# Second-layer attention: row sums inverted once per head by way of DRAM, outputs normalized and maxima made into rows on GpSimd

## The chip, the core and the metric

The kernel runs on one core of one Trainium2 chip. The metric is the device time of one execution in microseconds (us). The engines named here are TensorE (PE in the profile, PEld for its weight loads), VectorE (DVE), ScalarE (ACT), GpSimd (POOL) and SyncE (SP), whose queue issues the DMAs of this stage.

## What is computed

Two layers over an input of 2 batches x 1024 rows x 512 columns; the change lies in the second layer's attention:

```
xn = layernorm(x)
q, k = rope(xn @ Wq), rope(xn @ Wk)      # 32 query heads, 8 key heads, 16 columns each
scores = q k^T / 4, causal
ctx = softmax(scores) @ v                # each key head serves 4 query heads
x = x + (ctx @ Wo) * silu(ffn(xn))
```

## The kernel before

For each of the 2 batches the first layer runs, then the second. The second layer's attention goes through 8 groups g, one per key head with its 4 query heads; two groups make a pair n = g // 2, and the 128 rows of one slice of `ctxT` hold the 8 heads of a pair. In a group there are two query pairs p (heads 0-1 and 2-3), since two heads of 64 stacked rows share the 128 rows of an operand.

The softmax needs each query's maximum first. So scores are computed twice. `q_scores` (L921) has queries on the partitions; VectorE takes each row's maximum from PSUM (`maximum`, L1555 and L1558) through a ring of 4 banks. `max_rows` (L1561 to L1571, VectorE) then joins the halves of a maximum (L1566) and writes it, negated and split in a high and a low part, as two more columns of the stacked queries `q_st` (L1568, L1570). These are transposed a second time (T2) so that `k_scores` (L930), with keys on the partitions, yields scores less the maximum. ScalarE takes the exponential (L1206) into `p1`, GpSimd masks the diagonal blocks (`mask_diagonal`, L635), and `pv1` (L952) multiplies with the values, which carry 16 columns of ones beside the 16 of the head: PSUM then holds for each head 16 rows of output and 16 equal rows of the sum of exponentials.

The order is written out by hand. A group has 12 steps c, one per chunk of keys and queries: 4 of the first half of the queries, 8 of the second. In step c the TensorE issues k-scores of step c + 2, interleaved with q-scores of a later query pair (`qm_turn`: p = 1 of group g + 1 in the first six steps, p = 0 of group g + 2 in the last six), then one half of a transpose out of the table `X_STEP` (K: stacked keys; T1: queries; T2: queries with their maxima), then `pv1` of step c. The engines follow the same table in their own loops, and semaphores tie them. Transposes of kind T1 share VectorE's ring, those of kinds K and T2 share ScalarE's ring of 3 banks with the k-scores. GpSimd's loop goes over the chunks with a diagonal, c = 0 to 3 and 8 to 11, and builds stacked keys and queries of later groups in between (L603 to L627).

After steps 3 and 11 ScalarE copies one half of the queries' output out of PSUM into `o_st` (`out_evac`, L1212). SyncE then moves it with 8 DMAs per half: for each of the 4 heads 16 rows into `ctxT` (L491) and 16 rows of sums into `sumT` (L493). Once both groups of a pair are moved, VectorE divides (`divide_half`, L1573 to L1580): a reciprocal of 128 x 512 (L1577) and a product (L1579) for each half. It does that for pair n in steps 3 and 4 of group 2n + 2, and for the last pair behind all groups. At the end `ctxT` is multiplied with Wo (L1013), and VectorE forms the output.

Of the kernel before, what the change touches and what calls it, by code (L numbers as in the profile page):

```python
# [7 lines left out]
F = mybir.dt.float32  # L8
# [6 lines left out]
P = 128  # L15
B, S, E = 2, 1024, 512
NT = S // P
# [23 lines left out]
def build(nc, a, out):  # L41

    ctx = ExitStack()
    with ctx:
# [32 lines left out]
        g0_dram = nc.dram_tensor("g0_scratch", [B * S, E], F, kind="Internal").ap()  # L77
        weff_dram = nc.dram_tensor("weff_scratch", [P, EC * E], F, kind="Internal").ap()
# [78 lines left out]
        with phd:  # L157
# [27 lines left out]
            nm1 = sbuf(phd, "nm1", [P, 2, 2, 2, NT])  # L185
            junk = sbuf(phd, "junk", [P, 4, 512], BF)
# [21 lines left out]
            "km_psum", "km_exp", "p_masked", "v1_ones", "pv1_psum", "pv1_evac", "o_moved0", "o_moved1", "ctx_ready", "y_psum", "y_ready", "y_stored0", "y_stored1",  # L208
# [144 lines left out]
        X_STEP = {0: ("T2", 1, 0, 0), 1: ("T2", 1, 0, 1), 2: ("K", 2, 0, 0), 3: ("K", 2, 0, 1), 4: ("T1", 2, 0, 0),  # L353
# [20 lines left out]
        def ring_orders():  # L374
# [15 lines left out]
            return {x: n for n, x in enumerate(kr)}, {x: n for n, x in enumerate(qr)}  # L390

# [7 lines left out]
        def _(sp):  # L399
# [22 lines left out]
            for b in range(B):  # L422
# [60 lines left out]
                for g in range(NQ1):  # L483
                    for half in range(2):
                        sp.wait_ge(s["pv1_evac"], ONE + 2 * NQ1 * b + 2 * g + half + 1)
                        cols = slice(512 * half, 512 * half + 512)
                        if half == 0 and g % 2 == 0:
                            sp.wait_ge(s["ctx_ready"], ONE + NQ1 * b + max(g - 2, 0))
                        for j in range(GQ):
# [15 lines left out]
        def _(pool):  # L505
# [26 lines left out]
            for b in range(B):  # L532
# [105 lines left out]

                for t in range(NT):
# [11 lines left out]
                whole = slice(0, NT)  # L651
                pool.wait_ge(s["km_psum"], NKR * b + K_RING["T2", 0, 1, 1] + 1)
# [3 lines left out]
                for g in range(NQ1):  # L656
                    for c in DIAG:
# [361 lines left out]
        def _(act):  # L1019
# [12 lines left out]
            for b in range(B):  # L1032
# [175 lines left out]
                def out_evac(g, half):  # L1208

                    act.wait_ge(s["pv1_psum"], P0 + 2 * g + half + 1)  # L1210
                    act.wait_ge(s[f"o_moved{half}"], ONE + 16 * 2 * GQ * (NQ1 * b + g))
# [22 lines left out]
        def _(dve):  # L1234
# [50 lines left out]
            for b in range(B):  # L1285
# [253 lines left out]
                Q1 = NQR * b  # L1539
# [46 lines left out]
                for g in range(NQ1):  # L1586
                    for c in range(CH):
                        q = qm_turn(g, c)
                        if q:
                            for e in range(q[2], q[2] + GQ):  # L1590
                                maximum(q[0], q[1], e)
                            if q[2] + GQ == 2 * CH:
                                max_rows(q[0], q[1])
# [89 lines left out]
```

## Time and profile before

| | us |
|---|---|
| median of 3 runs | 3752.68 |
| lowest and highest run | 3749.0, 3753.74 |
| the profiled execution, its own time | 3759.33 |
| its span, first to last instruction | 3757.4 |
| TensorE, VectorE, ScalarE, GpSimd busy | 3510.9, 2637.6, 1862.0, 1285.0 |

A line of the windows view has the stretch, its length, then the busy time (and number of instructions) of PE, PEld, DVE, ACT and POOL in it, the granted TensorE clock as a share of 2.4 GHz, the share of the DMA engines and GB/s. The timeline gives instructions in order: start, duration, engine, line, operation, tiles, and in brackets the idle time of that engine just before, with what ended it. SPq is the queue on which SyncE issues DMAs.

### The profile page before, as it was taken

How to read it: one execution, taken by the hardware profiler on the slowest of the kernel's cores; microseconds unless marked ns; L12 is line 12 of the kernel's file. 1: busy time of each engine (PE TensorE's matmuls, PEld its weight loads, DVE VectorE, ACT ScalarE, POOL GpSimd, SP SyncE). 2: the span in 40 equal slices, each digit the busy share in tenths (PEclk: the TensorE clock that was granted, in tenths of full speed). 3: DMA queues.
4: the chain of work that ended last, by engine and by line, in shares of the span. 5: the costliest groups of instructions: out<-in, count | busy, mean ns of one | idle time of the engine just before them, and what ended most of it. 6: DMA issues, size and time to landing. Idle time of an engine off the chain costs nothing.

```text
span 3757.4 us, 57955 instructions
## 1 busy us (share of the span) xinstructions
PE 3510.9 (93%) x21648; PEld 2789.5 (74%) x21648; DVE 2637.6 (70%) x4921; ACT 1862.0 (50%) x3820; POOL 1285.0 (34%) x1321
## 2 busy tenths in 40 slices
PE   6899999999999997988988999999999999978889
PEld 5688888888888886644367888888888888865443
DVE  5677767677776776788366777776677767768882
ACT  1455555555555552366414555555555555514663
POOL 2543343434434312232134343433434343032220
PEclk8999999999999998789679999999999999987896
DMA  4211110111111010000022110111111010100001
GB/s 151 71 29 37 26 40 21 43 30 34 34 30 40 18 57 31 15 14 16 15 89 68 26 40 24 43 30 31 37 26 40 23 43 23 46 31 18 15 16 33
DMA packets 75576, 136.59 MB, mean 36 GB/s; under 512 B 12963, under 2 KB 13733, under 8 KB 74789
## 3 DMA queue, kind: packets, MB, share of 16 engines
q1 hardware_dynamic: 72932, 127.65, 12.2%
q10 hardware_dynamic: 2368, 5.24, 0.4%
q8 instruction: 176, 2.88, 0.3%
q14 instruction: 100, 0.81, 0.1%
HBM read 73.08 MB, written 9.44 MB: 22 GB/s over the span
## 4 chain that ended last, share of the span: by engine, by line
PE 81%; DVE 7%; issue 4%; ACT 4%; POOL 2%; DMA 1%; POOLq 0%; DVEq 0%; SPq 0%; ACTq 0%
PE psum L228 19%; PE psum L230 19%; PE psum L229 19%; PE psum L800 10%; PE psum L952 5%; PE psum L930 4%; ACT p L1206 2%; PE psum L911 2%; PE psum L789 1%; PE psum L921 1%; DVE sumT L1577 1%; DVE nm L1558 1%; DVE junk L1555 1%; PE psum L1013 1%; DVE probs L1418 1%
## 5 line engine op out<-in xcount | busy, mean ns | idle before, releaser
L1427 DVE TENSOR_TENSOR pT_lo<-psum,pT_hi 128x512 fp32r<-128x512 f32 (+1 forms) x1024 | 589.9, 617 | 477.4 <-ACT pT_hi L1132 477.4
L1123 ACT ACTIVATE probs<-psum,stat 128x896 f32<-128x896 f32 x512 | 518.6, 1013 | 333.1 <-DVE stat L1410 331.3
L1132 ACT ACTIVATE pT_hi<-psum 128x512 fp32r<-128x512 f32 (+1 forms) x1024 | 501.3, 544 | 317.0 <-PE psum L800 307.2
L1410 DVE TENSOR_REDUCE stat<-psum 128x1 f32<-128x896 f32 x512 | 552.4, 1079 | 2.5 <-PE psum L230 2.3
L228 PE MATMUL psum<-pT_hi,v_lo 128*128 128x256 f32 x1792 | 500.5, 279 | 3.9 <-issue 3.7
L1418 DVE TENSOR_SCALAR probs<-probs,stat 128x896 f32<-128x896 f32 x512 | 491.2, 959 | 18.2
L230 PE MATMUL psum<-pT_hi,v_hi 128*128 128x256 f32 x1792 | 501.1, 280 | 0.0
L229 PE MATMUL psum<-pT_lo,v_hi 128*128 128x256 f32 x1792 | 498.6, 278 | 0.0
L800 PE MATMUL psum<-ident,probs 128*128 128x128 f32 x3584 | 475.8, 273 | 0.3
L228 PE MATMUL psum<-kT_hi,qT_lo 128*128 128x512 f32 (+1 forms) x1024 | 459.9, 449 | 6.9 <-ACT probs L1123 6.9
L563 POOL TENSOR_TENSOR qT_lo<-q_f,qT_hi 128x512 fp32r<-128x512 f32 x128 | 172.2, 1345 | 849.7 <-ACT qT_hi L1067 849.7
L800 PEld LDWEIGHTS psum<-ident,probs 128*128 128x128 f32 x3584 | 408.4, 140 | 19.9 <-issue 0.6
L1206 ACT ACTIVATE p<-psum 128x512 f32<-128x512 f32 (+3 forms) x768 | 324.8, 502 | 197.7 <-PE psum L930 195.7
L230 PE MATMUL psum<-kT_hi,qT_hi 128*128 128x512 f32 (+1 forms) x1024 | 375.8, 367 | 0.0
L229 PE MATMUL psum<-kT_lo,qT_hi 128*128 128x512 f32 (+1 forms) x1024 | 371.8, 363 | 0.0
L228 PEld LDWEIGHTS psum<-pT_hi,v_lo 128*128 128x128 f32 x1792 | 337.5, 188 | 12.9 <-issue 8.0
L229 PEld LDWEIGHTS psum<-pT_lo,v_hi 128*128 128x128 f32 x1792 | 336.3, 188 | 4.9
L230 PEld LDWEIGHTS psum<-pT_hi,v_hi 128*128 128x128 f32 x1792 | 338.1, 189 | 0.0
L930 PEld LDWEIGHTS psum<-qTb,kT 64*128 64x128 f32 x768 | 139.2, 216 | 266.5 <-ACT p L1206 141.7
L930 PE MATMUL psum<-qTb,kT 64*128 64x512 f32 (+3 forms) x768 | 277.1, 458 | 40.4 <-ACT p L1206 35.4
L921 PE MATMUL psum<-kT,qTa 64*128 64x512 f32 (+3 forms) x768 | 261.9, 463 | 9.1 <-DVE nm L1558 3.9
L553 POOL TENSOR_TENSOR q_f<-raw,cosT 128x512 f32<-128x512 f32 x128 | 204.4, 1597 | 179.9 <-ACT raw L1061 170.5
(234 smaller groups left out, 7216.6 us busy)
## 6 DMA issues: line engine op xcount, KB each, us to landing
swp<-raw SPq DMA_DIRECT2D x320, 128.0 KB, 2.3
w_st<-in_wq SPq DMA_DIRECT2D x64, 256.0 KB, 2.6
w_st<-in_wo SPq DMA_DIRECT2D x64, 256.0 KB, 2.6
pr_x<-in_x SPq DMA_DIRECT2D x1, 4096.0 KB, 14.0
xn<-in_x ACTq DMA_DIRECT2D x2, 2048.0 KB, 9.4
w_st<-in_wk SPq DMA_DIRECT2D x16, 256.0 KB, 2.6
w_st<-in_wv SPq DMA_DIRECT2D x16, 256.0 KB, 2.6
g_scratch<-xn SPq DMA_DIRECT2D x2, 2048.0 KB, 8.6
```

The costliest lines, as they stand in the source:

```text
L228: pe.matmul(dst, ll, rh, start=start, stop=False)
L229: pe.matmul(dst, lh, rl, start=False, stop=False)
L230: return pe.matmul(dst, lh, rh, start=False, stop=stop)
L800: last = pe.matmul(psum[:, TA + i // 4, (i % 4) * P:(i % 4 + 1) * P], probs[:, t % 3, i * P:(i + 1) * P], ident[:], start=True, stop=True, ...
L921: pe.matmul(psum[:, QM + n % NQM, 0:w], qTa[rows, p, i * P:(i + 1) * P], kT1[rows, g % 3, k0:k0 + w], start=True, stop=True).then_inc(s["q ...
L930: pe.matmul(psum[:, KM + n % NKM, 0:w], kT1[rows, g % 3, i * P:(i + 1) * P], qTb[rows, 2 * (g % 2) + j // 2, q0:q0 + w], start=True, stop= ...
L1123: act.activation(probs[:, t % 3, :], psum[:, 2 * (t % 2):2 * (t % 2) + 2, :] .rearrange("p a n -> p (a n)")[:, 0:KEYS], ACT.Exp, bias=stat ...
L1132: act.activation(pT_hi[:, (t // 2) % 2, 4 * k:4 * k + n, (t % 2) * P:(t % 2 + 1) * P], psum[:, TA + k, 0:n * P].rearrange("p (k n) -> p k ...
L1206: act.activation(p1[:, c % 3, j, 0:w], psum[:, KM + n % NKM, 0:w], ACT.Exp).then_inc(s["km_exp"], 1)
L1410: dve.tensor_reduce(stat[:, 0, t % 4:t % 4 + 1], psum[:, 2 * (t % 2):2 * (t % 2) + 2, :] .rearrange("p a n -> p (a n)")[:, 0:KEYS], AX.X, ...
L1418: dve.tensor_scalar(probs[:, t % 3, :], probs[:, t % 3, :], stat[:, 2, t % 4:t % 4 + 1], None, ALU.mult)\
L1427: dve.tensor_tensor(pT_lo[dst], psum[:, TA + k, 0:n * P].rearrange("p (k n) -> p k n", k=n), pT_hi[dst].bitcast(F), ALU.subtract).then_inc ...
```

## The change

- Two scratch tensors in DRAM, `sums_dram` and `recip_dram`, and two small SBUF tiles: `nmn` (negated maxima) and `rc1` (128 x 64).
- For pairs 0 to 2 (n < NPR = 3) SyncE no longer copies the sums of a head 16 times into `sumT`. Per half and group it moves 4 context blocks, then the 4 rows of sums to DRAM in one DMA. After the second group of a pair it waits until all is moved, loads the pair's 8 x 1024 sums as 128 x 64 into `rc1`, waits for VectorE's reciprocal of them (step 1 of the next group), writes them to DRAM, waits for that, and spreads each head's row over its 16 rows of `sumT` with 8 broadcasting DMAs.
- GpSimd does the products with `ctxT` for those pairs, two of 128 x 512, behind its mask of step 3 of group 2n + 2. The last pair is divided by VectorE as before.
- In `max_rows` VectorE keeps only the join of the halves, and does it after the first maximum of the following query pair. GpSimd does the rest in three operations with drains between them: behind its mask of step 1 (p = 0 of group g + 1) and behind that of step 3 (p = 1). VectorE waits for it before it reuses the buffer of maxima. The low part of the queries, built behind the mask of step 0 before, now comes behind that of step 1.
- `X_STEP`: the transposes K of group g + 2 come at steps 0 and 1, and T2 of group g + 1, p = 0, at steps 2 and 3; before it was the other way round.

```diff
-        X_STEP = {0: ("T2", 1, 0, 0), 1: ("T2", 1, 0, 1), 2: ("K", 2, 0, 0), 3: ("K", 2, 0, 1), 4: ("T1", 2, 0, 0),
+        X_STEP = {0: ("K", 2, 0, 0), 1: ("K", 2, 0, 1), 2: ("T2", 1, 0, 0), 3: ("T2", 1, 0, 1), 4: ("T1", 2, 0, 0),
...
+        NPR = NQ1 // 2 - 1
+        def moved(b, g):
+            a_batch, both = 2 * NPR * (GQ + 1) + 2 * 2 * GQ, 2 * GQ
+            return ONE + 16 * (a_batch * b + (GQ + 1) * min(g, 2 * NPR) + both * max(g - 2 * NPR, 0))
...
@@ SyncE, for each half of group g
                         for j in range(GQ):
                             rows = slice((g % 2) * 64 + j * D1, (g % 2) * 64 + (j + 1) * D1)
-                            sp.dma_start(ctxT[rows, g // 2, cols], o_st[VS * j:VS * j + D1, half, :])\
+                            sp.dma_start(ctxT[rows, n, cols], o_st[VS * j:VS * j + D1, half, :])\
                                 .then_inc(s[f"o_moved{half}"], 16)
-                            sp.dma_start(sumT[rows, (g // 2) % 2, cols], o_st[VS * j + SUM_AT:VS * j + SUM_AT + D1, half, :])\
+                            if n == NPR:
+                                sp.dma_start(sumT[rows, n % 2, cols], o_st[VS * j + SUM_AT:VS * j + SUM_AT + D1, half, :])\
+                                    .then_inc(s[f"o_moved{half}"], 16)
+                        if n < NPR:
+                            sp.dma_start(sums_dram[b, n, GQ * (g % 2):GQ * (g % 2) + GQ, cols], o_st[SUM_AT:P:VS, half, :])\
                                 .then_inc(s[f"o_moved{half}"], 16)
+                    if g % 2 == 1 and n < NPR:
+                        for half in range(2):
+                            sp.wait_ge(s[f"o_moved{half}"], moved(b, g + 1))
+                        need(sp, "recip_out", 16 * (NPR * b + n))
+                        sp.dma_start(rc1[:], sums_dram[b, n, :, :].rearrange("j (a k) -> (j a) k", k=rc1.shape[1]))\
+                            .then_inc(s["sums_in"], 16)
+                        sp.wait_ge(s["recip1"], NPR * b + n + 1)
+                        sp.dma_start(recip_dram[b, n, :, :].rearrange("j (a k) -> (j a) k", k=rc1.shape[1]), rc1[:])\
+                            .then_inc(s["recip_out"], 16)
+                        sp.wait_ge(s["recip_out"], 16 * (NPR * b + n + 1))
+                        for j in range(2 * GQ):
+                            sp.dma_start(sumT[j * D1:(j + 1) * D1, n % 2, :], recip_dram[b, n, j:j + 1, :].partition_broadcast(D1)[:, 0, :])\
+                                .then_inc(s["recip_spread"], 16)
...
@@ GpSimd
+                def max_rows(g, p):
+                    pool.wait_ge(s["nm_max"], P0 + 2 * g + p + 1)
+                    heads = q_st[:, g % 2, :, 2 * p:2 * p + 2, :]
+                    m = nm1[:, p, :, 0, :].rearrange("p h t -> p t h")
+                    pool.drain()
+                    pool.tensor_scalar(nmn[:, p, :, :], m, -1.0, None, ALU.mult)
+                    pool.drain()
+                    pool.tensor_copy(heads[:, :, :, MX], nmn[:, p, :, :])
+                    pool.drain()
+                    pool.tensor_tensor(heads[:, :, :, MX + 1], nmn[:, p, :, :], heads[:, :, :, MX].bitcast(F), ALU.subtract)\
+                        .then_inc(s["nm_ready"], 1)
+                def normalize(n):
+                    pool.wait_ge(s["recip_spread"], 16 * 2 * GQ * (NPR * b + n + 1))
+                    for half in range(2):
+                        cols = slice(512 * half, 512 * half + 512)
+                        pool.tensor_tensor(ctxT[:, n, cols], ctxT[:, n, cols], sumT[:, n % 2, cols], ALU.mult)\
+                            .then_inc(s["ctx_ready"], 1)
...
+                for p in range(2):
+                    max_rows(0, p)
...
-                        if 1 <= g < NQ1 - 2 and c == 0:
+                        if c == 1 and g + 1 < NQ1:
+                            max_rows(g + 1, 0)
+                        if 1 <= g < NQ1 - 2 and c == 1:
                             q_stack_lo(g + 2, whole, True)
+                        if c == 3 and g % 2 == 0 and g > 0:
+                            normalize(g // 2 - 1)
+                        if c == 3 and g + 1 < NQ1:
+                            max_rows(g + 1, 1)
...
@@ VectorE
+                    if e == 0:
+                        need(dve, "nm_ready", P0 + max(2 * (g - 1) + p + 1, 0))
...
                 def max_rows(g, p):
-                    heads = q_st[:, g % 2, :, 2 * p:2 * p + 2, :]
...
+                    dve.wait_ge(s["qm_max"], Q1 + Q_RING["S", g, p, 2 * CH - 1] + 1)
+                    dve.tensor_tensor(nm1[:, p, :, 0, 4:NT], nm1[:, p, :, 0, 4:NT], nm1[:, p, :, 1, 4:NT], ALU.max)\
+                        .then_inc(s["nm_max"], 1)
+                def sum_recip(n):
+                    dve.wait_ge(s["sums_in"], 16 * (NPR * b + n + 1))
+                    dve.reciprocal(rc1[:], rc1[:]).then_inc(s["recip1"], 1)
...
-                        if g % 2 == 0 and g > 0 and c in (3, 4):
-                            divide_half(g // 2 - 1, c - 3)
+                        if g % 2 == 0 and g > 0 and c == 1:
+                            sum_recip(g // 2 - 1)
```

## Rows read from the trace of the kernel before

**Rows 1.** The page: busy time by engine; the granted clock in 40 slices.
```profile
PE 3510.9 (93%) x21648; PEld 2789.5 (74%) x21648; DVE 2637.6 (70%) x4921; ACT 1862.0 (50%) x3820; POOL 1285.0 (34%) x1321
...
PEclk8999999999999998789679999999999999987896
```

**Rows 2.** Windows, batch 0: start, groups 1 to 4, 6, 7; batch 1: groups 2, 4.
```profile
1535.00:1606.62 71.62, 66.06 (x338) 37.27 (x338) 61.19 (x206) 32.53 (x71) 12.99 (x25) 0.69 0.03 11
1606.62:1642.54 35.92, 33.59 (x238) 15.67 (x234) 27.70 (x91) 24.11 (x56) 9.64 (x17) 0.86 0.06 15
1642.54:1682.93 40.39, 34.01 (x238) 15.63 (x234) 35.16 (x95) 24.10 (x56) 9.65 (x17) 0.83 0.06 14
1682.93:1715.65 32.72, 29.56 (x238) 14.24 (x234) 27.51 (x91) 24.09 (x56) 9.65 (x17) 1.00 0.07 18
1715.65:1756.41 40.76, 34.15 (x238) 15.95 (x234) 35.17 (x95) 24.24 (x56) 9.65 (x18) 0.83 0.06 14
1789.12:1827.57 38.45, 34.37 (x192) 14.06 (x188) 23.19 (x61) 23.58 (x54) 5.08 (x8) 0.71 0.06 14
1827.57:1870.20 42.63, 39.97 (x162) 13.82 (x159) 4.05 (x2) 19.98 (x47) 5.07 (x8) 0.54 0.07 17
3500.90:3542.86 41.96, 35.56 (x238) 16.08 (x234) 35.26 (x95) 24.20 (x56) 9.65 (x18) 0.80 0.05 13
3575.57:3615.44 39.87, 32.66 (x238) 15.38 (x234) 35.15 (x95) 24.11 (x56) 9.65 (x18) 0.87 0.06 14
```

**Rows 3.** Timeline of GpSimd: first diagonal mask of group 4, batch 0.
```profile
1715.65 0.63 POOL L635 TENSOR_SCALAR_AFFINE_SELECT p<-p 128x512 f32<-128x512 f32 x1 [1.38 <-ACT p L1206]
```

**Rows 4.** Timeline of VectorE, group 4: maxima into rows, third step, first division.
```profile
1717.62 0.17 DVE L1566 TENSOR_TENSOR nm<-nm 128x8 f32<-128x8 f32 x1
...
1718.68 1.28 DVE L1558 TENSOR_REDUCE nm<-psum 128x1 f32<-128x512 f32 x2
...
1723.42 1.29 DVE L1558 TENSOR_REDUCE nm<-psum 128x1 f32<-128x512 f32 x2
...
1727.75 3.35 DVE L1577 RECIPROCAL sumT<-sumT 128x512 f32<-128x512 f32 x1
1731.17 0.69 DVE L1579 TENSOR_TENSOR ctxT<-ctxT,sumT 128x512 f32<-128x512 f32 x1
```

**Rows 5.** Timeline of TensorE in group 2: transposes behind the two halves of the division.
```profile
1659.41 0.75 PE L911 MATMUL psum<-ident_r,q_st 128*128 128x128 f32 x4 [2.35 <-DVE nm L1555]
...
1665.94 0.75 PE L911 MATMUL psum<-ident_r,q_st 128*128 128x128 f32 x4 [1.73 <-DVE nm L1555]
```

**Rows 6.** Timeline of the SP queue: moves of group 3's second half.
```profile
1718.27 0.51 SPq L491 DMA_DIRECT2D ctxT<-o_st  x1
1718.83 0.58 SPq L493 DMA_DIRECT2D sumT<-o_st  x1
1719.46 0.58 SPq L491 DMA_DIRECT2D ctxT<-o_st  x1
```

**Rows 7.** DMA issues over the span: KB each, median us from issue to landing.
```profile
sumT<-o_st SPq DMA_DIRECT2D x128, 32.0 KB, 2.0
out<-y_sb SPq DMA_DIRECT2D x16, 256.0 KB, 2.0
...
bias_b<-in_bias SPq DMA_DIRECT2D x2, 256.0 KB, 7.9
```

**Rows 8.** Timeline of GpSimd around the start of group 4.
```profile
1710.71 0.13 POOL L606 MEMSET k_st<- 128x32 f32 x1
...
1713.76 0.52 POOL L621 MEMSET q_st<- 128x512 f32 x1
...
1716.45 1.28 POOL L627 TENSOR_TENSOR q_st<-q,q_st 128x512 fp32r<-128x512 f32 x1 [0.17 <-issue]
```

**Rows 9.** Timelines of group 3: VectorE's seventh step; TensorE's transposes of step 7.
```profile
1702.92 1.29 DVE L1558 TENSOR_REDUCE nm<-psum 128x1 f32<-128x512 f32 x2 [0.65 <-PE psum L921]
...
1706.36 0.54 PE L911 MATMUL psum<-ident_r,q_st 128*128 128x128 f32 x4
```

More of the change, by code:

```diff
@@ L77, in build @@
         g0_dram = nc.dram_tensor("g0_scratch", [B * S, E], F, kind="Internal").ap()
+        sums_dram = nc.dram_tensor("sums_scratch", [B, KV1 // 2, 2 * GQ, S], F, kind="Internal").ap()
+        recip_dram = nc.dram_tensor("recip_scratch", [B, KV1 // 2, 2 * GQ, S], F, kind="Internal").ap()
         weff_dram = nc.dram_tensor("weff_scratch", [P, EC * E], F, kind="Internal").ap()
@@ L185, in build @@
             nm1 = sbuf(phd, "nm1", [P, 2, 2, 2, NT])
+            nmn = sbuf(phd, "nmn", [P, 2, NT, 2])
+            rc1 = sbuf(phd, "rc1", [P, 2 * GQ * S // P])
             junk = sbuf(phd, "junk", [P, 4, 512], BF)
@@ L207, in build @@
             "wo1_loaded", "kst_ready", "qst_ready", "qm_psum", "qm_max", "nm_ready",
-            "km_psum", "km_exp", "p_masked", "v1_ones", "pv1_psum", "pv1_evac", "o_moved0", "o_moved1", "ctx_ready", "y_psum", "y_ready", "y_stored0", "y_stored1",
+            "km_psum", "km_exp", "p_masked", "v1_ones", "pv1_psum", "pv1_evac", "o_moved0", "o_moved1", "ctx_ready", "y_psum",
+            "nm_max", "sums_in", "recip1", "recip_out", "recip_spread", "y_ready", "y_stored0", "y_stored1",
         )}
@@ L636, in mask_diagonal @@
                                        pattern=[[0, GQ], [1, P]], channel_multiplier=-1).then_inc(s["p_masked"], 1)
+                Q1, P0 = NQR * b, 2 * NQ1 * b
+                def max_rows(g, p):
[15 more added lines that the diff above has]
+                            .then_inc(s["ctx_ready"], 1)
                 for t in range(NT):
@@ L1210, in out_evac @@
                     act.wait_ge(s["pv1_psum"], P0 + 2 * g + half + 1)
-                    act.wait_ge(s[f"o_moved{half}"], ONE + 16 * 2 * GQ * (NQ1 * b + g))
+                    act.wait_ge(s[f"o_moved{half}"], moved(b, g))
                     act.activation(o_st[:, half, :], psum[:, Y1, :], ACT.Copy).then_inc(s["pv1_evac"], 1)
@@ L1536, in _ @@
                 dve.drain()
-                Q1 = NQR * b
+                Q1, P0 = NQR * b, 2 * NQ1 * b
                 def stack_evac(x):
@@ L1561, in max_rows @@
                 def max_rows(g, p):
-                    heads = q_st[:, g % 2, :, 2 * p:2 * p + 2, :]
-                    m = nm1[:, p, :, 0, :].rearrange("p h t -> p t h")
-                    dve.drain()
-                    dve.tensor_tensor(nm1[:, p, :, 0, 4:NT], nm1[:, p, :, 0, 4:NT], nm1[:, p, :, 1, 4:NT], ALU.max)
-                    dve.drain()
-                    dve.tensor_scalar(heads[:, :, :, MX], m, -1.0, None, ALU.mult)
-                    dve.drain()
-                    dve.scalar_tensor_tensor(heads[:, :, :, MX + 1], m, -1.0, heads[:, :, :, MX].bitcast(F),
-                                             ALU.mult, ALU.subtract).then_inc(s["nm_ready"], 1)
+                    dve.wait_ge(s["qm_max"], Q1 + Q_RING["S", g, p, 2 * CH - 1] + 1)
[4 more added lines that the diff above has]
+                    dve.reciprocal(rc1[:], rc1[:]).then_inc(s["recip1"], 1)
                 def divide_half(n, half):
                     cols = slice(512 * half, 512 * half + 512)
-                    dve.wait_ge(s[f"o_moved{half}"], ONE + 16 * 2 * GQ * (NQ1 * b + 2 * n + 2))
+                    dve.wait_ge(s["ctx_ready"], ONE + NQ1 * b + 2 * n + half)
+                    dve.wait_ge(s[f"o_moved{half}"], moved(b, 2 * n + 2))
                     dve.reciprocal(sumT[:, n % 2, cols], sumT[:, n % 2, cols])
@@ L1584, in _ @@
                         maximum(g, p, e)
-                    max_rows(g, p)
+                        if e == 0 and (g, p) != (0, 0):
+                            max_rows(g - (1 - p), 1 - p)
                 for g in range(NQ1):
@@ L1591, in _ @@
                                 maximum(q[0], q[1], e)
-                            if q[2] + GQ == 2 * CH:
-                                max_rows(q[0], q[1])
+                                if e == 0:
+                                    max_rows(q[0] - (1 - q[1]), 1 - q[1])
+                            if q == (NQ1 - 1, 1, 2 * CH - GQ):
+                                max_rows(NQ1 - 1, 1)
                         x = x_turn(g, c)
```

1 line of the change is left out of this document (added).

## The prediction

> **What bounds the kernel now.** I read the page first, to see which engine is full and at which clock: over the whole span the TensorE is busy 93% of the time, and its granted clock is full except in a few slices, among them the two second-layer attention stages [rows 1]. The change touches only those stages, so I cut each into its head groups with the windows view, from the first diagonal mask of one group to that of the next (the mask of group 4 is the anchor +0 below [rows 3]). The reader is to see that the groups are not alike [rows 2]. Group 3, which divides nothing, takes 32.72 us at clock 1.00. Groups 2 and 4 of batch 0, in which VectorE divides the outputs of the pair before, take 40.39 and 40.76 us at clock 0.83; in batch 1 they take 41.96 and 39.87. VectorE's work in them is 35.2 us against 27.5.
>
> Next, VectorE in order of time shows why [rows 4]. In group 4 the reciprocal takes 3.35 us and the multiply 0.69; each pair of groups has two of each, so 2 x (3.35 + 0.69) = 8.1 us, close to the 7.7 us by which the work differs. The TensorE's timeline of group 2 shows who pays: its transposes wait 2.35 and 1.73 us for VectorE's maxima [rows 5], and the granted clock over that group is 0.83. So VectorE ends last in groups 2 and 4, and the rest of the loss is clock, given back slowly after the stall.
>
> **What the change removes.** Three of a batch's four divisions go, each of two halves; that of the last pair stays on VectorE at the end and costs what it did. VectorE keeps one reciprocal of 128x64 per pair: 64/512 of 3.35 us is 0.42, say 0.5 us. It also loses two of its three small operations per maximum row: from 17.62 to the next reduce at 18.68 they take 1.06 us [rows 4]; the remaining one and its wait cost about 0.2.
>
> **What it adds, link by link, in an even group** (times from the mask +0). The SP queue starts moving the second half of the odd group at 1718.27, which is +2.6 [rows 6]. Issues follow each other by 0.63 us (1718.83 to 1719.46), the first by 0.55. Now four context moves go first and the sums fifth, so the sums are issued at +2.6 + 0.55 + 3 x 0.63 = +5.1. A landing takes 2.0 us from issue, for a move inside SBUF as for a 256 KB write to DRAM [rows 7]. The sums land at +7.1, the reload at +9.2. VectorE, which reaches that point at about +7 (its third step starts at 1723.42, +7.8, and the 1.06 us above are gone), waits some 2 us and is done with the reciprocal at +9.7. The write lands at +11.8; eight broadcasts, the last issued 7 x 0.63 later, land at +18.3. GpSimd multiplies two halves; its two-input 128x512 operation takes 1.28 us [rows 8], so +21. Behind that, on the same engine, stands the row of maxima for the next group. VectorE's first maximum of the seventh step starts at 1702.92 in group 3, +20.0 [rows 9]; with the chain of three small GpSimd operations and drains (bounds: a 128x32 memset, 0.13, and a 128x512 memset, 0.52 [rows 8]; I take 0.35 with its drain, as they have 16 columns) the row is ready at +22. The transposes that need it start at 1706.36, +23.4 [rows 9]. It fits, with 1.4 us to spare.
>
> The 2.5 us that VectorE loses at step 1 are mostly covered: four PSUM banks stand between it and the TensorE, and it has gained 0.85 us before. I price the TensorE's loss at 0.5 us (bounds 0 and 2.5). SP is held by this chain until +16; its next work, half 0 of the even group, needs to be moved only before the same half of the next group, some 33 us after its evacuation, so that costs nothing. GpSimd's own masks of steps 2 and 3 now wait behind the first row of maxima and the low parts of the queries (1.28 us), but GpSimd works only 9.65 us of a group [rows 2]; if that cover went, each microsecond would be one on the products. K before T2 in the transposes gives the row one more step, and T2 at step 2 finds it ready; nothing is counted for it.
>
> **The clock.** Group 1 divides nothing and still took 35.92 us at clock 0.86 [rows 2]. So part of the clock loss may stay: I add 1.0 us to an even group, about a third of group 1's excess of 3.2. The Trainium skill ("TensorE: Matmul & The Clock Gate", Part 1) says that the slow clock is the default and activity lifts it. By that rule alone, with the stalls gone, the even groups would be as group 3, and the sum below 4 us larger; group 1's row speaks against counting on it.
>
> **The sum.** Groups 2 and 4, both batches: 40.39 + 40.76 + 41.96 + 39.87 = 163.0 now; after, 4 x (32.7 + 0.5 + 1.0) = 136.8; gain 26.2. Group 6 takes 38.45 us at clock 0.71: its maxima end half-way, the TensorE then has too little to do and the clock stays down whatever VectorE does, as in group 7 (42.63 us at 0.54) [rows 2]. I take 3.5 us (bounds 0 and 7), 7 for two. The start of the stage, 71.62 us with VectorE busy 61.2 and three rows of maxima in it, gains 1.5 (0 to 2.5), 3 for two. In the other groups the small operations hid behind TensorE work: 2 in all. Together 38 us. The profiled execution took 3759.3 us (span 3757.4), 0.18% above the median 3752.7; I take the sum off the median: **3715 us**.
>
> **Rivals.**
> - *The chain through DRAM is late.* Four landings stand in a row, then GpSimd. The nearest row for a broadcast from DRAM is that of the bias, 7.9 us, though 256 KB and behind other loads [rows 7]. With a landing of 3 us on average everything is 4 us later: the row of maxima comes 2.6 us after the transposes want it, and VectorE waits 4 us at step 1. Even groups of 36.5 us: gain 17 there, 5 elsewhere, 3731 us. For it: none of these transfers is in the trace. Against: the 2.0 us of two unlike moves. The Trainium skill ("DMA: Bandwidth & Descriptors", Anatomy of one DMA) says the fixed 2 us are mostly the write's receipt and can be surprisingly long when DRAM is the target; the write of the output, 2.0 us, does not show it. Chance 0.18.
> - *Slower: GpSimd becomes the bound, at one place,* the multiply in front of the second row of maxima. It decides when the spread of the reciprocals lands later than about +28, that is from a mean landing of some 4.4 us, where the lateness has eaten the 7.7 us won. At 4.7 us the row comes about 9.5 us late, even groups take some 42 us, group 6 loses as well: 3765 us. Chance 0.08.
> - *The change does little:* the stall goes, but even groups fall to group 1's state or the freed time is waited for elsewhere, and the small operations on GpSimd cost what is left: 3749 us, 0.08.
> - *The clock also holds through groups 6 and 7.* Some 60 us per batch run at half clock there; ScalarE's work of 20 of 42.6 us in group 7 shows how far that could shrink. A fifth of it would be 24 us for two batches: 3691 us. Against: nothing in those groups' products changes. Chance 0.06.
>
> **How the numbers follow.** The forecast has 0.60: 3715 us. A measurement of this kernel tells about 0.2%, 7.5 us, from no change. Faster by more: forecast, the late chain and the held clock, 0.84. The same: the little change, 0.08. Slower: 0.08. The range runs from 3699 (the upper ends of the gains: 32.2 in the even groups with clock and stall at their best, 14 in group 6, 5 at the start, 2 in the rest) to 3742 (landings of 3.4 us on average: the row 4.2 us late, even groups of 37.9, 11 us gained there and nothing elsewhere).
>
> **What would show it.** Right: groups 2 and 4 within 33 to 35.5 us at a clock near 1.00; VectorE waiting 1.5 to 3 us in front of a 0.5 us reciprocal of 128x64, at step 1 of groups 2, 4 and 6; GpSimd's two multiplies of 1.3 us ending near +21; no TensorE wait at the transposes of step 7. Wrong: transposes of step 7 waiting for GpSimd; landings well over 2 us in the chain; even groups at 36 us with the clock at 0.85 though no VectorE stall is left; or a GpSimd operation of 128x16 that takes over a microsecond.

## The result, and the profile after

The changed kernel takes **3694.9 us** (median of four runs, 3690.1 to 3702.7) where the kernel before, beside it, takes 3753.2 (3749.0 to 3755.8): ratio 0.9842, with its 95% interval 0.9826 to 0.9859, or 58 us less. The forecast was 3715, and the time lies below the low end of the range, 3699. The profiled execution took 3690.1 us (span 3688.3), 4.8 below its median and the fastest of the four; that of before was 6.1 above its own [rows 1 belong to it]. So the two traces differ by 69 us, and that is the sum which the table has to explain.

The table has the length of each head group in us, from its first diagonal mask to the next group's, as [rows 2]; group 7 counts here up to the end of the last evacuation of its outputs.

| | g0 | g1 | g2 | g3 | g4 | g5 | g6 | g7 |
|---|---|---|---|---|---|---|---|---|
| before, batch 0 | 33.26 | 35.92 | 40.39 | 32.72 | 40.76 | 32.71 | 38.45 | 38.89 |
| before, batch 1 | 33.29 | 34.17 | 41.96 | 32.71 | 39.87 | 32.72 | 38.47 | 38.89 |
| after, batch 0 | 32.87 | 32.21 | 32.21 | 32.20 | 32.61 | 32.22 | 30.18 | 25.67 |
| after, batch 1 | 32.77 | 32.20 | 32.20 | 32.20 | 36.39 | 32.19 | 30.14 | 36.76 |

Groups 2 and 4 of both batches went from 163.0 to 133.4 us (29.6 less), groups 1, 3 and 5 from 201.0 to 193.2 (7.7 less), groups 6 and 7 from 154.7 to 122.8 (32.0 less). With about 1 us in group 0 and the start of the stage that is 70 us, against the 69 between the traces. Nearly half of it comes from the two groups in which the forecast saw 7 us, all of them in group 6.

The page after, busy time by engine and the granted clock in 40 slices, to set beside [rows 1]; VectorE lost 62 us of work, GpSimd gained 39.

```profile
PE 3460.9 (94%) x21648; PEld 2774.5 (75%) x21648; DVE 2575.7 (70%) x4839; ACT 1859.9 (50%) x3820; POOL 1323.7 (36%) x1429
...
PEclk8899999999999998899979999999999999987998
```

The windows of the kernel after, with the columns of [rows 2] (length; busy PE, PEld, DVE, ACT, POOL; granted clock; DMA share; GB/s): batch 0 from the first q-score product of the stage to the end of group 0, groups 1, 2, 4, 6 and 7; then groups 4 and 7 of batch 1.

```profile
1538.10:1608.45 70.35, 66.21 (x338) 37.21 (x338) 59.14 (x198) 31.94 (x69) 15.80 (x37) 0.69 0.02 6
1608.45:1640.66 32.21, 29.39 (x238) 14.12 (x234) 26.34 (x87) 24.09 (x56) 11.00 (x23) 1.00 0.04 9
1640.66:1672.87 32.21, 29.60 (x238) 14.50 (x234) 26.68 (x88) 24.09 (x56) 13.53 (x26) 1.00 0.11 29
1705.07:1737.68 32.61, 29.96 (x238) 14.70 (x234) 26.66 (x88) 24.30 (x56) 13.51 (x25) 1.00 0.11 29
1769.90:1800.08 30.18, 26.35 (x195) 11.59 (x191) 14.38 (x54) 23.07 (x55) 8.95 (x17) 1.00 0.14 33
1800.08:1825.75 25.67, 21.84 (x148) 8.19 (x149) 4.06 (x2) 19.21 (x47) 5.09 (x8) 1.00 0.10 22
3521.13:3557.52 36.39, 34.00 (x238) 16.22 (x234) 26.85 (x88) 24.32 (x56) 13.50 (x26) 0.86 0.10 25
3619.85:3656.61 36.76, 34.14 (x147) 11.39 (x148) 4.05 (x2) 19.67 (x47) 5.12 (x8) 0.55 0.07 15
```

The even groups are now like the odd ones, VectorE's work in them down from 35.2 to 26.7 us, and in batch 0 the clock is full from group 1 on. Group 6 holds it too: 1.00, where before it had 0.71. Group 7 did so in one batch and not in the other: the same products take 25.67 us at 1.00 and 36.76 at 0.55, in one execution. Up to the point where the clock falls in the second, 3.4 us into the group, the longest waits of the TensorE in the two are 0.38 and 0.39 us for ScalarE, so these waits do not tell the two apart. Group 4 of batch 1 shows a dip, 0.86.

The chain through DRAM in group 4 of batch 0, whose first mask (+0) is at 1705.07. First the SP queue, to set beside [rows 6]:

```profile
1707.69 2.40 SPq L504 DMA_DIRECT2D ctxT<-o_st  x4
1710.14 0.52 SPq L510 DMA_DIRECT2D sums_scratch<-o_st  x1
1712.08 0.34 SPq L516 DMA_DIRECT2D rc<-sums_scratch  x1
1714.89 0.34 SPq L519 DMA_DIRECT2D recip_scratch<-rc  x1
1716.37 3.77 SPq L523 DMA_DIRECT2D sumT<-recip_scratch  x8
```

VectorE in the same group, to set beside [rows 4]:

```profile
1714.31 0.55 DVE L1633 RECIPROCAL rc<-rc 128x64 f32<-128x64 f32 x1 [1.64 <-DMA rc<-sums_scratch]
```

GpSimd, to set beside [rows 8]: the three small operations of a row of maxima, the two multiplies, and the first and the last operation of the row behind them.

```profile
1708.36 0.26 POOL L677 TENSOR_SCALAR nmn<-nm 128x16 f32<-128x16 f32 x1 [0.48 <-DVE nm L1627]
1708.75 0.21 POOL L679 CAST q_st<-nmn 128x16 fp32r<-128x16 f32 x1
1709.12 0.24 POOL L681 TENSOR_TENSOR q_st<-nmn,q_st 128x16 fp32r<-128x16 f32 x1
...
1721.95 2.51 POOL L689 TENSOR_TENSOR ctxT<-ctxT,sumT 128x512 f32<-128x512 f32 x2 [9.97 <-DMA sumT<-recip_scratch]
...
1725.97 0.26 POOL L677 TENSOR_SCALAR nmn<-nm 128x16 f32<-128x16 f32 x1 [1.51 <-DVE nm L1627]
...
1726.73 0.24 POOL L681 TENSOR_TENSOR q_st<-nmn,q_st 128x16 fp32r<-128x16 f32 x1 [0.15 <-issue]
```

The TensorE's transposes that take this row, to set beside [rows 9]; they wait for nothing:

```profile
1728.40 0.54 PE L972 MATMUL psum<-ident_r,q_st 128*128 128x128 f32 x4
```

The DMA issues of the span, to set beside [rows 7]: the three kinds that are new (KB each, us to landing).

```profile
sumT<-recip_scratch SPq DMA_DIRECT2D x48, 64.0 KB, 2.2
...
rc<-sums_scratch SPq DMA_DIRECT2D x6, 32.0 KB, 1.8
...
recip_scratch<-rc SPq DMA_DIRECT2D x6, 32.0 KB, 1.5
```

So the chain ran as forecast and a little early. The sums were issued at +5.1 (forecast +5.1), VectorE waited 1.64 us (2), its reciprocal took 0.55 (0.5) and ended at +9.8 (+9.7). The broadcasts were issued 0.47 us apart rather than 0.63 and landed at +16.9 (+18.3); the multiplies ended at +19.4 (+21). The row was ready at +21.9 (+22), 1.4 us before the transposes at +23.3. The three small operations of a row span 1.0 us (1708.36 to 1709.36; forecast three times 0.35). In front of the second row GpSimd waited 1.51 us for VectorE's maxima, so the multiplies have 2.9 us of room.

In group 4 of batch 1, the one with the dip (+0 at 3521.13), the first link is late: the four context moves take SP 3.42 us to issue instead of 2.40, and the sums go out at +6.1. VectorE then waits longer for the reload, and the TensorE for the maxima behind it:

```profile
3530.79 0.55 DVE L1633 RECIPROCAL rc<-rc 128x64 f32<-128x64 f32 x1 [2.08 <-DMA rc<-sums_scratch]
```

```profile
3531.94 0.50 PE L982 MATMUL psum<-kT,qTa 64*128 64x512 f32 x1 [0.50 <-DVE nm L1621]
```

At this place the wait of 1.64 us on VectorE in batch 0 left the TensorE 0.07 us of idle time, and the waits of about 1.0 us in groups 2 left none; so some 1.5 us were covered. The granted clock is 1.00 up to 3534 and 0.50 from 3536 on, and it stays there until about 3545. That the wait of 0.50 us brought the fall, 2.6 us later, fits the trace; no run shows it.

### The profile page after: what moved, and what is told of

It is laid out like the page before. It is cut to its first block, busy times and chain, and to the rows that moved or that the text cites. A ratio compares the mean times of both kernels' runs of the same rounds, so it can differ in the third digit from the quotient of the medians.

```text
span 3688.3 us, 57997 instructions
## 1 busy us (share of the span) xinstructions
PE 3460.9 (94%) x21648; PEld 2774.5 (75%) x21648; DVE 2575.7 (70%) x4839; ACT 1859.9 (50%) x3820; POOL 1323.7 (36%) x1429
## 4 chain that ended last, share of the span: by engine, by line
PE 81%; DVE 6%; ACT 4%; issue 4%; POOL 2%; DMA 2%; POOLq 0%; SPq 0%; DVEq 0%; ACTq 0%
PE psum L233 20%; PE psum L235 19%; PE psum L234 19%; PE psum L861 10%; PE psum L1013 4%; PE psum L991 3%; ACT p L1267 3%; PE psum L972 2%; PE psum L850 1%; PE psum L982 1%; DVE nm L1621 1%; PE psum L1074 1%; DVE junk L1618 1%; DVE probs L1479 1%; DMA swp<-raw 1%
## 5 line engine op out<-in xcount | busy, mean ns | idle before, releaser
L991 PEld LDWEIGHTS psum<-qTb,kT 64*128 64x128 f32 x768 | 127.4, 195 | 235.9 <-ACT p L1267 158.0
L991 PE MATMUL psum<-qTb,kT 64*128 64x512 f32 (+3 forms) x768 | 255.5, 418 | 41.5 <-ACT p L1267 39.0
```

The lines of the kernel that those rows point to most:

```text
L991: pe.matmul(psum[:, KM + n % NKM, 0:w], kT1[rows, g % 3, i * P:(i + 1) * P], qTb[rows, 2 * (g % 2) + j // 2, q0:q0 + w], start=True, stop= ...
```

## The experiments

Two questions stood after the result. Why did group 6 speed up, which the prediction had down as short of work? And which part of the change gives what?

**Why group 6 speeds up.** The trace of before, cut into stretches of 2 us inside group 6, shows the fall that a window over the whole group (0.71) hides. First the windows, then VectorE's reciprocal of the first half, then the TensorE's wait for the maxima that stand behind it:

```profile
1802.00:1804.00 2.00, 1.90 (x11) 0.53 (x11) 2.00 (x1) 1.52 (x4) 0.00 (x0) 1.00 0.14 33
1804.00:1806.00 2.00, 0.58 (x3) 0.50 (x2) 1.93 (x7) 0.60 (x1) 0.00 (x0) 0.75 0.24 56
1806.00:1808.00 2.00, 2.00 (x11) 1.44 (x13) 2.00 (x5) 1.50 (x3) 0.00 (x0) 0.50 0.17 42
```

```profile
1800.66 3.35 DVE L1577 RECIPROCAL sumT<-sumT 128x512 f32<-128x512 f32 x1
```

```profile
1805.44 0.58 PE L921 MATMUL psum<-kT,qTa 64*128 64x256 f32 x1 [1.42 <-DVE nm L1555]
```

The clock is at 1.00 until the products wait for VectorE, and at 0.50 after; it stays there to the end of group 7. The first experiment moves that one division, in the kernel before, behind the point at which VectorE's maxima end (steps 8 and 9 of group 6):

```diff
-                        if g % 2 == 0 and g > 0 and c in (3, 4):
-                            divide_half(g // 2 - 1, c - 3)
+                        at = 8 if g == NQ1 - 2 else 3
+                        if g % 2 == 0 and g > 0 and c in (at, at + 1):
+                            divide_half(g // 2 - 1, c - at)
```

> The kernel before with one thing moved: in group 6 VectorE divides pair 2 in steps 8 and 9, where it has no maxima left, instead of steps 3 and 4. Groups 2 and 4 keep their stalls (40 to 42 us each). Theory A (the clock of groups 6 and 7 fell because the division stalled the TensorE in group 6, and once low nothing there lifts it): the stretch from group 6's first mask to the last output copy, 77.3 us before, takes 56 to 62 us at a clock near 1.00 in both batches; in all 30 to 42 us faster than before, ratio about 0.990. Theory B (the work of groups 6 and 7 is too light to hold the clock, as the prediction had it): the stretch takes 70 to 75 us, at most 10 us faster in all, ratio 0.997 to 1.000.

Measured: 3735.5 us, ratio 0.9950 (0.9934 to 0.9967), 20 us less. Its windows of groups 6 and 7, batch 0:

```profile
1789.74:1819.26 29.52, 25.78 (x195) 10.95 (x191) 23.18 (x61) 23.06 (x55) 5.07 (x9) 1.00 0.08 19
1819.26:1856.05 36.79, 34.17 (x147) 11.40 (x148) 4.05 (x2) 19.67 (x47) 5.07 (x8) 0.55 0.06 15
```

Both theories missed in part, each on one group. Group 6 goes from 38.45 us to 29.52 at full clock by the move of one division, so there the division was the cause. Group 7 still falls, to 0.55, though no product waits for VectorE in it: its one reciprocal, of the last pair's first half, starts at 1839.09, and the clock is down from 1822.7. The gain lies between the two forecasts.

The same from the other side: a kernel in which no division disturbs group 6 (e4, below), and the third pair's division put back at steps 3 and 4.

```diff
-                        if g == NQ1 - 2 and c >= CH // 2:
-                            divide_half((c - CH // 2) // 2, c % 2)
+                        if g == NQ1 - 2 and c in (3, 4):
+                            divide_half(2, c - 3)
+                        if g == NQ1 - 2 and c >= 8:
+                            divide_half((c - 8) // 2, c % 2)
```

> The kernel of the late divisions with one thing put back: VectorE divides pair 2 (reciprocal and multiply, 4.1 us each half) in steps 3 and 4 of group 6, as before the change; pairs 0 and 1 follow in steps 8 to 11. If the division at that place is what makes the clock fall in group 6: groups 6 and 7 take 74 to 78 us instead of 60.3 in both batches, some 30 us slower than the late divisions, 3710 to 3720 us. If, as with the two idle reciprocals, the place matters little: 61 to 66 us, 3688 to 3700 us.

Measured: 3713.0 us, ratio 0.9887 (0.9870 to 0.9903), 27 us more than e4. Group 6 of batch 0 and of batch 1:

```profile
1769.82:1807.68 37.86, 34.26 (x192) 13.46 (x188) 36.54 (x64) 23.36 (x54) 7.21 (x15) 0.73 0.06 14
...
3599.71:3637.66 37.95, 34.36 (x192) 13.57 (x188) 36.63 (x64) 23.47 (x54) 6.99 (x14) 0.73 0.07 15
```

8.3 and 8.4 us more in group 6 than e4's 29.55, near the clock of before (0.71); the other 11 us are group 7's, whose clock falls with it (33.57 and 38.89 us, for 30.8). Groups 6 and 7 together take 71.4 and 76.8 us, where the first theory had 74 to 78 in both. Taken away there and put back here, the division at steps 3 and 4 is what drops group 6's clock. Over all traced kernels it fell in each of the six groups 6 with this division at steps 3 and 4 (before, e3, e9), and in none of the ten in which VectorE divides later (e1, e4, e8, e10, e11).

A third try used the change itself, and stalled VectorE at the same steps by two reciprocals whose results nobody reads (added work, 2 x 3.35 us, and no multiply):

```diff
+                        if g == NQ1 - 2 and c in (3, 4):
+                            dve.reciprocal(y_sb[:, c - 3, :], bias_b[:])
```

> The changed kernel with two reciprocals of 128x512 more on VectorE in steps 3 and 4 of group 6 (3.35 us each, results not used), which puts the old stall back there and nowhere else. Theory (the stall in group 6 makes the clock fall, and what follows in groups 6 and 7 does not lift it): groups 6 and 7 together 74 to 78 us in both batches, as before (77.3), 25 to 40 us slower than the changed kernel, 3715 to 3735 us. Rival (the clock there falls or holds by chance or by the order of the transposes): groups 6 and 7 longer by the stall alone, 3 to 5 us each batch, 3698 to 3708 us.

Measured: 3699.2 us, ratio 0.9859 (0.9839 to 0.9880), no difference from the change. The windows of batch 0: group 6, then three of its stretches of 2 us.

```profile
1768.98:1801.36 32.38, 28.77 (x195) 12.67 (x191) 20.52 (x56) 23.26 (x55) 8.90 (x16) 0.89 0.11 31
...
1778.00:1780.00 2.00, 1.51 (x6) 0.90 (x7) 2.00 (x8) 1.23 (x3) 0.00 (x0) 0.89 0.07 16
1780.00:1782.00 2.00, 2.00 (x19) 1.19 (x17) 2.00 (x9) 1.60 (x4) 0.00 (x0) 0.50 0.30 102
...
1786.00:1788.00 2.00, 1.66 (x16) 1.10 (x16) 2.00 (x7) 1.28 (x3) 1.77 (x2) 0.90 0.23 50
```

VectorE's reload of the sums and the first added reciprocal, and the TensorE's wait between them:

```profile
1777.69 0.55 DVE L1633 RECIPROCAL rc<-rc 128x64 f32<-128x64 f32 x1 [1.60 <-DMA rc<-sums_scratch]
...
1781.60 3.35 DVE L1666 RECIPROCAL y_sb<-bias_b 128x512 f32<-128x512 f32 x1
```

```profile
1778.85 0.49 PE L982 MATMUL psum<-kT,qTa 64*128 64x512 f32 x1 [0.49 <-DVE nm L1621]
```

A miss: group 6 got 2 us longer, in batch 1 too (32.13), not 8. Group 7 took 37.57 us at 0.53 and 32.25 at 0.68. The clock of group 6 falls here before the first added reciprocal, behind a wait of 0.49 us (0.23 in batch 1) for the maxima that the reload had held up, and is back at full by 1788, in the middle of the added work. Behind the added reciprocals the TensorE waits for no maximum. So the edit did not make the stall of before again, and it neither confirms nor refutes the first theory. It does show that a fall inside group 6 is not always kept to its end. Whether the reload's wait made the clock fall is not shown: in the changed kernel the TensorE waits 0.23 and 0.29 us at the same place of group 6, and the clock stays at 1.00. What lets the clock come back here and not in e9 was not tried.

**Which part gives what.** The division's part alone: the rows of maxima back on VectorE right behind a block's last maximum, and the transposes in the order of before. The core of the edit to the changed kernel:

```diff
-        X_STEP = {0: ("K", 2, 0, 0), 1: ("K", 2, 0, 1), 2: ("T2", 1, 0, 0), 3: ("T2", 1, 0, 1), 4: ("T1", 2, 0, 0),
+        X_STEP = {0: ("T2", 1, 0, 0), 1: ("T2", 1, 0, 1), 2: ("K", 2, 0, 0), 3: ("K", 2, 0, 1), 4: ("T1", 2, 0, 0),
...
-                        if c == 1 and g + 1 < NQ1:
-                            max_rows(g + 1, 0)
...
+                    dve.tensor_scalar(heads[:, :, :, MX], m, -1.0, None, ALU.mult)
```

> The changed kernel with the rows of maxima back on VectorE, and the order of transposes and of GpSimd's parts as before: only the division by way of DRAM and GpSimd is left of the change. Theory A: groups 2 and 4 take about 33 us instead of 40 to 42, groups 6 and 7 hold the clock; 50 us or more faster than before, ratio about 0.986. Theory B: groups 2 and 4 as well, but groups 6 and 7 at half clock, some 30 us faster, ratio about 0.992. If the rows on GpSimd carried much of the gain: under 25 us.

Measured: 3709.5 us, ratio 0.9878 (0.9862 to 0.9894). Groups 1, 2 and 6 of batch 0:

```profile
1609.64:1645.54 35.90, 33.58 (x238) 15.66 (x234) 27.68 (x91) 24.11 (x56) 9.64 (x17) 0.86 0.04 8
1645.54:1678.80 33.26, 29.76 (x238) 14.56 (x234) 28.40 (x92) 24.09 (x56) 12.17 (x20) 1.00 0.12 28
...
1777.92:1807.65 29.73, 26.40 (x195) 11.65 (x191) 17.32 (x58) 23.27 (x55) 7.57 (x10) 1.00 0.14 34
```

The other part alone: rows on GpSimd and the new order, the division back on VectorE as before.

```diff
-                        if c == 3 and g % 2 == 0 and g > 0:
-                            normalize(g // 2 - 1)
...
-                        if g % 2 == 0 and g > 0 and c == 1:
-                            sum_recip(g // 2 - 1)
+                        if g % 2 == 0 and g > 0 and c in (3, 4):
+                            divide_half(g // 2 - 1, c - 3)
```

> The kernel before with the rows of maxima on GpSimd and the transposes in the new order, the division on VectorE in steps 3 and 4 as before. Theory A: groups without division 32.2 us instead of 32.7, groups 2 and 4 still 39 to 41, groups 6 and 7 still at half clock; 3 to 8 us faster than before, ratio 0.998 to 0.999. Rival (the new order is what holds the clock): groups 6 and 7 near 56 us, 25 us or more faster.

Measured: 3737.5 us, ratio 0.9960 (0.9946 to 0.9973). Groups 1 and 2 of batch 0:

```profile
1607.33:1639.54 32.21, 29.40 (x238) 14.12 (x234) 26.36 (x87) 24.09 (x56) 10.96 (x23) 1.00 0.08 17
1639.54:1678.99 39.45, 32.43 (x238) 15.18 (x234) 34.01 (x91) 24.08 (x56) 10.96 (x24) 0.91 0.07 15
```

The division's part is worth about 46 us (1.2% of 3753), the rows' part about 15 (0.4%); together 61 against 58. The rows' part gave more than expected, and the windows show where: group 1 has no dip any more (32.21 us at 1.00, where the division's part alone leaves 35.90 at 0.86), groups 3 and 5 are 0.5 us shorter, and groups 2 and 4 on average 1.3. The 7 us in each of groups 2 and 4, and the clock of group 6 (29.73 us here, 31.69 at 0.95 in batch 1), belong to the division.

The order of the transposes, undone alone (the two X_STEP lines above, and nothing else):

> The changed kernel with the transposes in the order of before: T2 of the next group at steps 0 and 1, K at steps 2 and 3. The row that T2 needs is ready on GpSimd at +4.4; the transposes of step 0 would start at about +3.2. If that wait is the TensorE's: 1 to 2 us more in each of groups 0 to 6, 33.2 to 34.2 us a group, 12 to 25 us slower than the changed kernel. If the order has no price: the same within its scatter.

Measured: 3740.2 us, ratio 0.9956 (0.9942 to 0.9971): 45 us lost against the change, more than expected. The transposes then stand at step 0 and wait for the row from GpSimd; the TensorE's line, and the windows of groups 2 and 3:

```profile
1688.72 0.72 PE L972 MATMUL psum<-ident_r,q_st 128*128 128x128 f32 x4 [0.99 <-POOL q_st L681]
```

```profile
1649.79:1684.32 34.53, 30.69 (x238) 14.68 (x234) 26.65 (x88) 24.04 (x56) 13.50 (x25) 0.95 0.10 27
1684.32:1721.52 37.20, 33.37 (x238) 15.58 (x234) 26.52 (x87) 24.17 (x56) 11.01 (x24) 0.86 0.04 8
```

With a wait of 1 us a group got 2 to 5 us longer (groups 0 and 1 up to 6), the clock below 1.00 in both shown. So the reordering is no trimming: with the rows on GpSimd and the old order the kernel is 31 us slower than with the division's part alone (3740 against 3709), and with the new order 15 faster.

**How near the bound on GpSimd is.** Behind the two multiplies, five more of the same shape whose results nobody reads (added work):

```diff
+                            for k in range(5):
+                                pool.drain()
+                                pool.tensor_tensor(y_sb[:, 1, :], bias_b[:], bias_b[:], ALU.mult)
```

> The changed kernel with five multiplies of 128x512 and drains more on GpSimd behind the two that normalize (6.7 us, results not used), in groups 2, 4 and 6: GpSimd's multiplies end at +26 instead of +19.4, so the row of maxima is ready at about +27 and the transposes of step 7, wanted at +23.3, wait some 4 us. If the row behind the multiplies decides, as the rival on GpSimd had it: groups 2 and 4 take 36 to 39 us, groups 6 and 7 lose the clock, 20 to 50 us slower than the changed kernel. If there is more cover than the prediction counted: within 5 us of the changed kernel.

Measured: 3737.0 us, ratio 0.9947 (0.9933 to 0.9962). The five took 5.8 us, and the transposes of step 7 wait; the TensorE's line in group 4:

```profile
1735.48 0.72 PE L975 MATMUL psum<-ident_r,q_st 128*128 128x128 f32 x4 [3.22 <-POOL q_st L681]
```

Of 5.8 us the first 2.9 should be free by the room found above, the wait of 3.2 is near what is left. Groups 2 and 4 take 36.1 to 39.5 us, groups 6 and 7 again 76 to 78 together. The bound of the two slower rivals is there, where they had put it; in the change the multiplies are some 3 us away from it.

**A place for the division that needs neither DRAM nor GpSimd.** If the division hurts only while maxima are due, it could stay on VectorE and come after them, at steps 6 to 11 of group 6. That needs four buffers for the sums instead of two. On the kernel before:

```diff
+            sumU = sbuf(phd, "sumU", [P, 2, S])
...
-                        if g % 2 == 0 and g > 0 and c in (3, 4):
-                            divide_half(g // 2 - 1, c - 3)
+                        if g == NQ1 - 2 and c >= CH // 2:
+                            divide_half((c - CH // 2) // 2, c % 2)
```

> The kernel before with the division alone moved: four buffers of sums, pairs 0 to 2 divided by VectorE in steps 6 to 11 of group 6; rows of maxima on VectorE and transposes in the old order, no GpSimd, no DRAM. If the gain is VectorE's time in groups 2, 4 and 6, whoever does the division: groups 2 and 4 take 32.7 us, as group 3, group 6 29.5; 45 us or more faster than before, 3698 to 3710 us, no slower than the division by way of DRAM alone. If the way through DRAM does more than that: 3715 us or more.

Measured: 3703.6 us, ratio 0.9856 (0.9831 to 0.9882). Groups 2, 6 and 7 of batch 0 take 32.71, 29.52 and 37.57 us, the first two at clock 1.00; group 1 keeps its dip, 35.93. This alone gives what the change gives, within the intervals. With the rows on GpSimd and the new order too:

> The changed kernel without the way through DRAM: sums are copied 16 times as before, into four buffers, and VectorE divides pairs 0 to 2 in steps 6 to 11 of group 6, where it is idle; GpSimd multiplies nothing. Theory A (only VectorE's time beside the maxima counted): the same as the changed kernel within its scatter, 3688 to 3703 us, all groups 32.2. If VectorE's wait for the sums at step 1 (1.6 us) costs TensorE time: 3 to 8 us faster than the changed kernel. If the sixteen more DMAs of a pair delay something: slower than it.

Measured: 3686.2 us, ratio 0.9825 (0.9808 to 0.9841). Its interval overlaps the change's: not told apart from it. Groups 1 to 5 take 32.2 us without exception, in both batches. That one execution does not show the dip in group 4 to be gone with the way through DRAM: e9, whose groups 0 to 5 run the same instructions, has one in batch 0, and there no product waited for VectorE before the clock fell.

```profile
1701.78:1737.62 35.84, 33.53 (x238) 15.63 (x234) 26.61 (x87) 24.12 (x56) 10.96 (x23) 0.86 0.07 16
```

Groups 6 and 7 of batch 0 in e4:

```profile
1771.75:1801.30 29.55, 25.77 (x195) 10.99 (x191) 26.59 (x60) 22.84 (x55) 6.98 (x14) 1.00 0.08 18
1801.30:1832.09 30.79, 27.83 (x148) 9.71 (x149) 15.54 (x8) 19.54 (x47) 5.08 (x8) 0.72 0.08 18
```

**Group 7.** No product waits for VectorE there, and its clock still falls, now to 0.72. One explanation left is that its products alone are too few or too light to hold the clock, though in batch 0 of the changed kernel they held it. To test that, e4 with work added: from step 6 of group 6 on, two products per step whose results nobody reads, in two banks of VectorE's ring, which the q-scores no longer need.

```diff
+                            elif g >= NQ1 - 2 and j < 2:
+                                if g == NQ1 - 2 and c == CH // 2 and j == 0:
+                                    pe.wait_ge(s["qm_max"], Q1 + NQR)
+                                other = slice(HS * (1 - j % 2), HS * (1 - j % 2) + HS)
+                                pe.matmul(psum[:, QM + 1 + j, :], qTa[other, 0, 0:P], kT1[other, (NQ1 - 1) % 3, 0:512], start=True, stop=True)
```

> The kernel of the late divisions with two more 64x512 matmuls per step for the TensorE in the second half of group 6 and in group 7, beside k-scores of the other half of the rows; their results go to banks that nobody reads. If the light work of groups 6 and 7 makes the clock fall there: it holds, groups 6 and 7 together take 55 to 58 us instead of 60.3 in both batches, 3676 to 3684 us. If the fill only takes time: 61 to 66 us, 3690 us or more.

Measured: **3675.1 us**, ratio 0.9784 (0.9769 to 0.9798), the fastest kernel of the study. Groups 6 and 7 of batch 0:

```profile
1767.41:1796.95 29.54, 26.96 (x206) 11.90 (x203) 26.59 (x60) 22.89 (x55) 6.98 (x14) 1.00 0.08 18
1796.95:1824.87 27.92, 25.94 (x175) 10.17 (x173) 15.34 (x8) 19.36 (x47) 5.08 (x8) 0.94 0.09 20
```

More work made group 7 shorter, 27.92 us for 30.79 (27.93 for 30.78 in batch 1), by the clock: 0.94 for 0.72. That is 5.7 us of the 10.5 by which the two traces differ; 4.3 lie ahead of this stage in batch 0, where the kernels are the same, so not all of the 11 us between the medians is the added work's. With one product a step instead of two (`j < 1`):

> As the kernel with the fill, but one filling matmul per step instead of two. If the clock holds with one as well: groups 6 and 7 together 55.5 to 57.5 us, 3668 to 3677 us. If one is too little: near 60.3 us as without, 3680 to 3690 us.

Measured: 3678.7 us, ratio 0.9790 (0.9775 to 0.9804), not told apart from two, and between the two times expected. Group 7 takes 29.28 us in batch 0 and 31.86 in batch 1, where two gave 27.92 and 27.93 and none 30.79 and 30.78; so one product a step helped in one batch only.

## Why the prediction was wrong, point by point

- **The step that failed** is the term for group 6: "the TensorE then has too little to do and the clock stays down whatever VectorE does, as in group 7". It was put at 3.5 us each with an upper bound of 7. Group 6 gave 8.3 in each batch (38.45 to 30.18, 38.47 to 30.14). In the trace of before its clock falls in the stall behind the division and not earlier, and e1 and e9 show that the division is what makes it fall. The prediction had read one mean, 0.71, over a window in which the clock was 1.00 and then 0.50. It then took the reason that it gave for group 7, too little work (e8 speaks for it there), for that of group 6. Right in it is that the clock, once down, stayed down to the end of group 7.
- **Group 7**, put at nothing with that reason, gave 13.2 and 2.1. The 2.1 come from a group 7 that starts at full clock. The other 11.1 of batch 0 are luck as far as is known: the same products fell to 0.55 in batch 1.
- **The rival with the held clock** had 3691 us and a chance of 0.06. Its time is near the measured one, in part by that luck. It was right for group 6 and for one group 7 of two, and the chance was far too small for a case whose ground could have been read from the trace of before. The low end of the range is also mis-added: its own terms are 34.2, 14, 5 and 2, which give 3697.5 and not 3699; the measured time lies below both.
- **Groups 2 and 4**: right in mechanism, 34.2 us forecast for each, and 32.2 to 32.6 measured in three, 36.4 in the fourth; the gain 29.6 for 26.2. None lies within the 33 to 35.5 us that was to show it. The 1.0 us for a clock that stays down was not needed in three, and the 0.5 us at the reciprocal's wait is not seen in them either: a wait of 1.64 us on VectorE left the group within 0.4 us of group 3. In the fourth the TensorE did wait 0.50 us there, and the fall of the clock behind it makes the rest of 4.2 us: 36 us at 0.86, the length and clock that were to be a sign of being wrong, but with a wait for VectorE left in it. The Trainium skill ("TensorE: Matmul & The Clock Gate", Part 1) says that the slow clock is the default and activity lifts it. By that rule the even groups would be as group 3; three of four agree, 32.2 to 32.6 us at 1.00 beside group 3's 32.20.
- **Groups 1, 3 and 5**: 2 us forecast, 7.7 measured. Groups 3 and 5 gave the 2; the other 5.7 are group 1's dip, which was used as a sign that the clock stays down anyway. It goes with the rows' part: all four traced kernels with the rows on VectorE have it in both batches, and none of the eight with the rows on GpSimd and the new order. How is open. In batch 0 of the kernel before the clock falls at a product that waits 0.48 us for ScalarE (at 1620.65), and group 3 has the same wait at the same place at clock 1.00.
- **The start**: 3 us forecast for the two batches, 1.3 measured from the first q-score product to the end of group 0 (70.99 to 70.31 us and 71.02 to 70.36). VectorE's work fell, but the stage starts at a low clock as before (0.69 in both).
- **The chain through DRAM and the 1.4 us to spare at step 7**: right, link by link, within 1.6 us. Landings of 1.5, 1.8 and 2.2 us rule the late chain out; the write to DRAM is the shortest of them. In group 4 of batch 1 the sums went out 1 us later, with the wait named above.
- **The slower rival, GpSimd as the bound**: not the case, its place and price borne out by e6. **Little change**: excluded by the interval.
- **The order of the transposes**: no cost and no gain was booked for it. Undone, it costs 45 us (e7): it belongs to the rows' move and carries it.

Open: what decides whether group 7 holds its clock in the change (25.67 and 36.76 us in one execution), and why a wait of half a microsecond is followed by a fall of the clock in one group and not in the next. With two unread products a step, group 7 was short in both batches (e8); nothing tried here avoids the dips of group 4 for sure. The runs of the change are two near 3690 and two at 3700 and 3703, apart by about what group 7 gains or loses; as only one was traced, that this is the reason is not shown.

## What to carry to other kernels

When a window's mean clock lies between the two levels, cut it until each piece has one, and look at what ended just before the fall. Where the TensorE lives on VectorE's results, two reciprocals of 3.35 us cost more in clock than in waiting: in group 2 of before the TensorE is busy 4.5 us longer than in group 3 and idle 3.2 us longer, and in group 6 busy 8.6 us longer than in e1 and idle 0.3. Before a slow operation is moved to another engine and through DRAM, ask whether it can wait for a stretch in which its engine is free; here four buffers and a later step gave the same time. And a row that changes engines may need its reader moved to a later step with it, or the wait comes back at another place (e7).

## What the runs showed of the hardware that was not expected

Unread products made a stage shorter: two 512-column products per step took group 7 from 30.79 to 27.92 us, its clock from 0.72 to 0.94. The busy share does not tell whether a stretch will keep the clock: in the changed kernel the TensorE is 34.1 of 36.8 us busy in one group 7 and sits at 0.55, and 21.8 of 25.7 us busy in the other, on the same products, and sits at 1.00; the slow clock itself stretches the busy time. And waits of half a microsecond to 1.4 us for VectorE were followed by falls to 0.50 (e5, the kernel before); yet in e9 the clock fell in group 4 with no wait of the TensorE over 0.48 us, a wait that other groups have at full clock.
